# Causal attention on one core: another order of TensorE's work in the later half of a turn

**Trace summary.** One profiled execution on the slowest core, in us unless ns is written; L12 is line 12 of the kernel. 1 busy time (PEld: TensorE's weight loads), 2 busy tenths in 40 slices (PEclk: granted clock), 3 DMA queues, 4 the chain that ended last, 5 costly groups with the idle time before them and its releaser, 6 DMA issues.

```text
span 1299.5 us, 21387 instructions
## 1 busy us (share of the span) xinstructions
PE 1008.5 (78%) x6304; PEld 801.4 (62%) x6304; DVE 879.7 (68%) x2078; ACT 709.1 (55%) x1329; POOL 470.0 (36%) x507
## 2 busy tenths in 40 slices
PE   2332114999933898888889983899999999999998
PEld 1332114999932666666666662667677777777776
DVE  4746654777753677777767645676777878786765
ACT  2341212555523566666657641577676767676665
POOL 0255363000047545545453413233333333333333
PEclk9555556999976899999999996899999999999999
DMA  7000011222220010100000000000000000000000
GB/s 222 1 33 24 8 53 55 64 64 62 66 64 15 25 26 17 34 18 26 25 20 23 9 1 1 1 1 9 1 9 1 9 2 8 1 9 9 1 9 9
DMA packets 56574, 33.53 MB, mean 26 GB/s; under 512 B 16128, under 2 KB 54432, under 8 KB 56480
## 3 DMA queue, kind: packets, MB, share of 16 engines
q1 hardware_dynamic: 52384, 23.96, 6.7%
q0 software_dynamic: 4096, 8.40, 2.2%
HBM read 20.73 MB, written 11.60 MB: 25 GB/s over the span
## 4 chain that ended last, share of the span: by engine, by line
PE 67%; DVE 12%; ACT 8%; issue 7%; POOL 3%; DMA 1%; SPq 1%; another core or an unknown queue 1%; DVEq 0%; POOLq 0%; ACTq 0%
PE ps L1803 5%; PE ps L1782 4%; PE ps L1805 4%; PE ps L1804 4%; PE ps L1783 4%; PE ps L1784 4%; PE ps L1791 4%; PE ps L1567 3%; DVE nm L1237 3%; PE ps L1626 2%; PE ps L1608 2%; ACT pt L778 2%; PE ps L1533 2%; PE ps L1534 2%; PE ps L1514 2%
## 5 line engine op out<-in xcount | busy, mean ns | idle before, releaser
L657 POOL TENSOR_TENSOR hl<-h,hh 128x512 fp32r<-128x512 f32 x128 | 167.6, 1309 | 318.4 <-ACT hh L900 318.4
L1415 DVE TENSOR_TENSOR h<-sg,ps 128x512 f32<-128x512 f32 x256 | 174.0, 680 | 109.7 <-ACT sg L888 108.3
L888 ACT ACTIVATE sg<-ps 128x512 f32<-128x512 f32 x256 | 152.9, 597 | 99.9 <-PE ps L1784 99.0
L900 ACT ACTIVATE hh<-h 128x512 fp32r<-128x512 f32 (+1 forms) x264 | 165.2, 626 | 13.8 <-DVE h L1415 13.2
L1237 DVE TENSOR_REDUCE nm<-ps 128x4 f32<-128x512 f32 (+1 forms) x128 | 116.6, 953 | 41.6 <-PE ps L1608 41.2
L1791 PE MATMUL ps<-cwT,selr 128*128 128x512 f32 x256 | 103.3, 404 | 16.6 <-DVE h L1415 16.5
L1803 PE MATMUL ps<-hh,wh 128*128 128x512 f32 x256 | 102.8, 402 | 2.5 <-POOL hl L657 1.0
L1782 PE MATMUL ps<-xh,wh 128*128 128x512 f32 x256 | 103.7, 405 | 0.0
L1422 DVE TENSOR_TENSOR hl<-h,hh 128x512 fp32r<-128x512 f32 (+1 forms) x136 | 94.6, 695 | 12.3 <-ACT hh L900 12.3
L1783 PE MATMUL ps<-xl,wh 128*128 128x512 f32 x256 | 101.8, 397 | 0.0
L778 ACT ACTIVATE pt<-ps 128x1536 f32<-128x1536 f32 x64 | 92.4, 1444 | 16.5 <-PE ps L1588 16.5
(11 more groups left out here) (296 smaller groups left out, 2758.7 us busy)
## 6 DMA issues: line engine op xcount, KB each, us to landing
xb<-xs SPq DMA_DIRECT2D x72, 64.0 KB, 1.8
ys<-yb SPq DMA_DIRECT2D x72, 64.0 KB, 1.6
x_res<-in_L_attn_x_dram SPq DMA_DIRECT2D x4, 512.0 KB, 6.3
wst<-in_L_ffn_W_up_dram SPq DMA_DIRECT2D x32, 64.0 KB
wst<-in_L_ffn_W_down_dram SPq DMA_DIRECT2D x32, 64.0 KB
out_dram<-y SPq DMA_DIRECT2D x8, 256.0 KB, 2.3
stg<-in_L_ffn_Wg_dram SPq DMA_DIRECT2D x1, 1584.0 KB, 12.0
stu<-in_L_ffn_Wu_dram SPq DMA_DIRECT2D x1, 1584.0 KB, 16.0
```

The lines of the kernel that those rows point to most:

```text
L657: pool.tensor_tensor(hl4[:, u % 3, :], h4[:, u % 3, :], hh4[:, u % 3, :].bitcast(F32), op=ALU.subtract).then_inc(u_hlp, 1)
L888: act.activation(sg4[r, u % 3, :], bank[u % 3][r, :], ACT.Silu).then_inc(u_sg, 1)
L900: act.activation(hh4[r, u % 3, :], h4[r, u % 3, :], ACT.Copy).then_inc(u_hh, 1)
L1415: dve.tensor_tensor(h4[:, u % 3, :], sg4[:, u % 3, :], bank[3 + u % 2][:, :], op=ALU.mult).then_inc(u_h, 1)
```

**Old kernel.**

- device time, median of 3: 1297.31 us (1297.09 to 1300.96)
- the profiled execution: own time, span of its profile: 1301.28 us, 1299.5 us
- busy in the span: TensorE, VectorE, ScalarE, GpSimd: 1008.5, 879.7, 709.1, 470.0 us
- the 40 us from 580 to 620 us (attention): the same four: 35.51, 29.48, 25.12, 23.24 us
- granted TensorE clock in that stretch: 1.00 of full speed
- one turn, from one first `scores_q` on the chain of waits to the next: 571.30 to 594.31 us: 23.0 us

**Task.**

```python
def _L1_attn_ref(x, Wk, Wq, Wv, Wu, kln_w, kln_b, qln_w, qln_b):
    b, t, e = x.shape                      # 16, 256, 128
    h = HEADS                              # 16
    s = e // h                             # 8
    k = (x @ Wk.T).reshape(b, t, h, s)
    q = (x @ Wq.T).reshape(b, t, h, s)
    v = (x @ Wv.T).reshape(b, t, h, s)
    k = _ln(k, kln_w, kln_b)
    q = _ln(q, qln_w, qln_b)
    scalefactor = 1.0 / np.sqrt(s).astype(np.float32)
    dot = jnp.einsum('bqhs,bkhs->bhqk', q, k) * scalefactor
    causal = jnp.triu(jnp.ones((t, t), dtype=bool), k=1)
    dot = jnp.where(causal, -jnp.inf, dot)
    attn = jax.nn.softmax(dot, axis=-1)
    out = jnp.einsum('bhqk,bkhs->bqhs', attn, v).reshape(b, t, e)
    return out @ Wu.T
...
x = x + _L1_attn_ref(_layernorm(x, axis=-1), ...)
```

**Change tried.** On TensorE, `scores_q(1)` goes ahead of the second `with_maxima`, `scores_q(2)` ahead of `values(2)`, `scores_k(3)` ahead of the turning of the normalized output, and `scores_q(3)` ahead of the first `with_maxima` of the next sequence. On VectorE, `maxima(2)` goes ahead of `attended(1)`, and the copy of the first half of `q2T` goes away; ScalarE makes it, behind `exp(3)`. On ScalarE, `exp(1)` goes ahead of the second copy of the projections, and the two spreadings of the normalized keys and queries (`doubled`) part: the keys' stays ahead of `exp(3)`, the queries' goes behind `out_copy(3)`.

```diff
@@ ScalarE
-                def q2_copy(b):
-                    act.wait_ge(c_T2, 2 * b + 2)
-                    act.activation(q2T[:, 2:4, :].rearrange("p g t -> p (g t)"), bank[7], ACT.Copy).then_inc(c_q2, 1)
+                def q2_copy(b, c):
+                    act.wait_ge(c_T2, 2 * b + c + 1)
+                    act.activation(q2T[:, 2 * c:2 * c + 2, :].rearrange("p g t -> p (g t)"), bank[7], ACT.Copy).then_inc(
+                        c_q2 if c else c_q2d, 1)
...
+                def doubled(n, dst, c, again):
+                    act.wait_ge(c_wb, b2 * 2 + n)
+                    act.activation(dst[:, p, :, :, 0:S], heads4(nq[:, 0, :, :], c), ACT.Copy).then_inc(c_nh, 1)
+                    act.activation(dst[:, p, :, :, again:again + S], heads4(nq[:, 0, :, :], c), ACT.Copy).then_inc(c_dup, 1)
...
                 squares(0)
+                exp(1)
                 z_copy(1)
                 squares(1)
-                exp(1)
                 out_copy(0)
                 if E:
-                    q2_copy(i)
+                    q2_copy(i, 1)
                 out_copy(1)
...
                 exp(2)
                 out_copy(2)
+                if isinstance(i, int) and i == -2:
+                    act.wait_ge(c_const, 4)
+                if P1:
+                    doubled(1, ks, 1, 2 * S)
                 if F:
                     act.wait_ge(c_F3, i)
                     act.activation(ooT[:, :, :], bank[7][:, 0:2 * P].rearrange("p (u t) -> p u t", u=2),
                                    ACT.Copy).then_inc(c_F4, 1)
...
-                    for n, dst, c, again in ((1, ks, 1, 2 * S), (2, qs, 0, S)):
-                        act.wait_ge(c_wb, b2 * 2 + n)
...
-                exp(3)
-                out_copy(3)
+                exp(3)
+                if M:
+                    q2_copy(b1, 0)
+                out_copy(3)
+                if P1:
+                    doubled(2, qs, 0, S)
@@ VectorE
                 attended(0)
+                maxima(2)
                 attended(1)
-                maxima(2)
-                if M:
-                    q2_copy(b1)
                 maxima(3)
@@ TensorE
                 values(0)
+                scores_q(1)
                 if E:
...
                     with_maxima(p, i, 1)
-                scores_q(1)
                 values(1)
                 scores_k(2)
                 att_T(0)
+                scores_q(2)
                 values(2)
                 att_T(1)
-                scores_q(2)
+                scores_k(3)
                 if F:
                     pe.wait_ge(c_F2, 2 * i)
...
-                scores_k(3)
+                scores_q(3)
                 if M:
...
                     with_maxima(1 - p, b1, 0)
-                scores_q(3)
                 values(3)
```

More of the change, by code:

```diff
@@ L839, in act_turn @@
                                    ACT.Copy).then_inc(c_F4, 1)
-                if isinstance(i, int) and i == -2:
-                    act.wait_ge(c_const, 4)
+                exp(3)
+                if M:
+                    q2_copy(b1, 0)
+                out_copy(3)
                 if P1:
-                    for n, dst, c, again in ((1, ks, 1, 2 * S), (2, qs, 0, S)):
-                        act.wait_ge(c_wb, b2 * 2 + n)
-                        act.activation(dst[:, p, :, :, 0:S], heads4(nq[:, 0, :, :], c), ACT.Copy).then_inc(c_nh, 1)
-                        act.activation(dst[:, p, :, :, again:again + S], heads4(nq[:, 0, :, :], c), ACT.Copy).then_inc(c_dup, 1)
-                exp(3)
-                out_copy(3)
+                    doubled(2, qs, 0, S)
             turns(act_turn, act)
@@ L1238, in maxima @@
                         ins.then_inc(c_mx, 1)
-                def q2_copy(b):
-                    dve.wait_ge(c_T2, 2 * b + 1)
-                    dve.tensor_copy(q2T[:, 0:2, :].rearrange("p g t -> p (g t)"), bank[7]).then_inc(c_q2d, 1)
                 def place_maxima(c):
```

**Outcome.** Faster: a run takes 2.4% less time than it did.

The changed kernel takes 1266.93 us (median, 1263.89 to 1269.26) against 1297.46 us for the kernel before; the ratio is 0.9755, with a 95% interval of 0.974 to 0.977. That is 30.5 us less, twice the 15 us that were predicted and more than the 26 us that the prediction gave as a ceiling. The profiled execution took 1267.63 us, with a span of 1265.9 us. Between the two profiled executions, whose spans differ by 33.6 us, all of the difference lies in the attention: its first copy of the keys starts at 408.35 us of the span before and at 408.40 us after, its last exponential at 785.02 us before and at 750.93 us after.

The account below looks back on a forecast made before the run. The prediction took TensorE to set the pace in the attention turns; waits of 1.1 and 0.65 us covered, less 0.7 us, left about 1.05 us a turn, some 15 us: 1282 us, between 1271 and 1292.

Parts of the forecast that it names:

- the 26 us that the prediction gave as a ceiling: Attention turns: gain if both covered TensorE waits went altogether, 15 x 1.1 + 14 x 0.65 = 26 us.
- the wait for the third exponential: TensorE before the third values: 1.1 us a turn, to be covered by about 1.2 us of third query scores.
- the one for the fourth maxima: TensorE before turning the next keys: 0.65 us a turn, mostly covered by putting the last query scores ahead.
- the 0.7 us a turn that was taken off: Estimated cost: last exponential behind the later turned-output copy; GpSimd's 0.74 us query low parts ending close to TensorE's need.
- the wait for the copied queries stays: Head of the next turn: TensorE's 0.75 us wait for the copy of the turned queries was to remain.
- The queries' late spreading: ScalarE copies query tops after the last output copy, so GpSimd's low parts end late; counted within the 0.7 us cost.

**Why the prediction was right in direction and wrong in size.**

**What the gain is.** In the attention turns TensorE was busy for 35.5 of 40 us and is now busy for 39.3; a turn takes 20.6 us instead of 23.0 us. No work of TensorE was taken away. The kernel went from 1297.46 to 1266.93 us (ratio 0.9755).

**The main cause is an order of work on three engines that pays in full only together: TensorE's and VectorE's order in the later half of the turn, together with ScalarE's two spreadings (the copies that write the normalized keys and queries into their tiles) put on either side of the fourth exponential.** With the later half reordered and the spreadings left as they were, the kernel took 1302.2 us against 1302.32 us before (ratio 0.9999). With the spreadings moved as well it took 1274.56 us (0.9793). The change's first half adds the rest, some 5 us, to 0.9755. Single parts were worth little or less than nothing: the third scores of the queries ahead of the third values gave a ratio of 1.0008, the fourth scores ahead with the copy on ScalarE 1.006, the queries' spreading moved alone 0.9949. Both spreadings moved under TensorE's old order were not run.

**Right: the two waits that were named.** The prediction said that the wait for the third exponential (1.1 us a turn) and the one for the fourth maxima (0.65 us) would be covered. In the changed kernel they fell from 13.4 and 7.1 us to 2.4 and 1.9 us over 300 us of the trace, and nearly all that is left of the first row is the fourth exponential. But it took them for separate terms, and they are not: with the first covered alone, TensorE waited 11.3 us for the second normalization instead; with the second covered alone, it waited 5 us more for the third maxima.

**Wrong: the 0.7 us a turn that was taken off.** The prediction reckoned that the last exponential would stand behind the copy of the turned output, which comes later after the change, and that the queries' low parts, which GpSimd makes out of ScalarE's late copies, would be ready only about when TensorE wants them. Both came about, and cost little. In one turn of the changed kernel the scores were there at 528.53 us, and the exponential began 0.56 us later, right behind that copy (timeline: start us, us, engine, line, what; in brackets idle time and releaser):

```profile
528.81 0.38 ACT L848 ACTIVATE ooT<-ps 128x256 f32<-128x256 f32 x1 [1.10 <-PE ps L1712]
...
529.09 1.45 ACT L778 ACTIVATE pt<-ps 128x1536 f32<-128x1536 f32 x1
...
530.59 0.64 PE L1625 MATMUL ps<-pt,vp 128*9 128x256 f32 x8 [0.17 <-ACT pt L778]
```

The values waited for it for only 0.17 us, because TensorE had the fourth scores of the queries and the turning of the maxima to do first. Over the 300 us, the wait for exponentials is 0.18 us a turn (2.4 / 13). The low parts were ready 0.14 us before the queries were turned (533.15 and 533.29 us); that turning came 0.18 us later than before (1.34 instead of 1.16 us after the start of the turning of the keys), at the expense of a wait that followed anyway. So the term was mis-sized: about 0.2 us instead of 0.7 us. It would have been too small if both spreadings had stayed between that copy and the exponential: with the rest of the later half reordered, the values then waited 1.39 us in most turns, 15.0 us over the same stretch. The change moves the keys' spreading ahead of that copy and the queries' behind the last output copy.

**Wrong: "the wait for the copied queries stays".** Its row fell from 8.3 to 0.4 us, or to 2.3 us with the 1.9 us that the profile calls "issue" ahead of the same matmul. Most of the wait was a delay that had another cause. Before, GpSimd issued four gathers for a later batch at the head of most turns, and in nine turns the copies of the keys on ScalarE and VectorE began only as the third issue ended, 0.5 us after the turned keys were there; the queries' copy stands behind them. In such a turn 5.12 to 5.36 us passed from the turning of the keys to the first scores of the queries, and 4.64 us in turns without the delay; in the changed kernel it is 4.65 us in nearly every turn. The queries' late spreading, which the prediction entered as a cost, delays GpSimd's low parts and with them the gathers behind them, until the copies have begun. With that spreading moved alone, the kernel took 1296.28 us against 1302.12 us, and a turn 22.53 us against 23.02 us; with the gathers moved alone, the copies began 0.5 us earlier, too, though the gathers then did harm elsewhere and the kernel took 1311.77 us.

**The sum.** The prediction came to some 15 us. The deduction, at about 0.2 us a turn instead of 0.7 us, gives back some 7 us; the delay beside the gathers, 0.5 us in nine turns, gives 5 us; and the change's first half, for which the prediction had put nothing, gives 5 us. As an estimate from these numbers that is some 32 us, where the medians differ by 30.5 us and the spans of the two profiled executions by 33.6 us.

**What the spreadings' place is worth, and what is open.** The 27.6 us that it is worth with the later half reordered were not parted by a run of their own, but the last turns of the traces, which have no gathers, part them roughly. With the spreadings as before, a turn took 23.2 to 23.4 us beside gathers and 22.0 us without; with the spreadings moved, 20.87 us either way. So some 1.3 us a turn came with the gathers beside the head of the turn, and 1.1 us without them, close to what the wait for the fourth exponential lost (1.39 to 0.17 us). Why a gather holds the copies is open. The Trainium skill, "Perfetto Trace Analysis", section "Optimization Strategies", says to work on the engines that block the critical path when the matmul engine is idle. The traces agree, with an addition: the engine that a wait names (VectorE for the maxima, ScalarE for the exponential) had to be taken together with the one that would be named next, for the 13.4 us of waits that went when the third exponential was covered alone came back as 11.3 us before another instruction.

**What to carry to other kernels.**

In a software pipeline of in-order engines, a row of waits is a price only if nothing else would end last in its place: ask for each wait that is covered what the engine meets next, and whether that is ready by then. Where a reorder moves a producer later on one engine, look at what is queued behind it on the others; here the place of four small copies decided between 0 and 27 us. And when a copy starts later than its named releaser ends, look at what the other engines were doing in that gap before calling the gap fixed. A row of waits that falls is not yet a gain, either: a wait can go on under another name, so look at whether the turn became shorter.

**What the runs showed of the hardware that was not expected.**

Copies on ScalarE and VectorE that wait for TensorE can begin late while GpSimd is issuing indirect gathers. In the kernel before, nine of the 16 first copies of the keys began 0.50 to 0.75 us after the matmuls they wait for had ended, each within 0.05 us of the end of a gather's issue that was under way as the matmuls ended: at 567.88 us where the issue ended at 567.89 us and the matmuls at 567.33 us. The other seven began 0.03 or 0.04 us after the matmuls. In the changed kernel, in that kernel without its first half, and in those with only the queries' spreading or only the gathers moved, the gathers come behind these copies once the pipeline is filled, and all 64 first copies began within 0.05 us of the matmuls' end. TensorE itself went on in that time. The end of an issue is no general rule for the start: with the later half reordered and the spreadings as before, four of the ten late copies began in the middle of the third issue, and one copy was on time (615.78 us, matmuls until 615.75 us) though an issue ran from 615.42 to 616.38 us.

Small VectorE copies beside GpSimd were slower as well: the cast of the maxima took 0.41 us at 566.24 us, beside a gather's issue, 0.59 us at 556.43 us, beside one of GpSimd's own products and no gather, and 0.18 us at 704.07 us, where GpSimd did neither. The Trainium skill, "SBUF — State Buffer", section "Who interferes with whom", says that VectorE and GpSimd share a port pair and that one of them can block the other for a whole instruction, which fits the slow casts; it also says that PE and ACT never wait on anyone, and ScalarE's late start does not fit that, if the cause is a port at all. By what path ScalarE is held (the port, or a late signal from TensorE) was not tried.

TensorE's granted clock fell in the kernel with the gathers in mid-turn. There TensorE stood idle for 1.92 us ahead of the third values, which began at 564.92 us, and the clock was half, 1.2 of 2.4 GHz, for some microseconds after (busy times of PE, PEld, DVE, ACT and POOL by stretch, then the granted clock, DMA):

```profile
562.00:564.00 2.00, 1.00 (x8) 0.77 (x7) 1.57 (x6) 1.46 (x4) 0.60 (x1) 1.00 0.12 33
564.00:566.00 2.00, 1.08 (x16) 0.51 (x16) 0.00 (x0) 0.86 (x1) 1.84 (x4) 0.80 0.01 4
566.00:568.00 2.00, 2.00 (x12) 1.29 (x8) 0.55 (x2) 0.39 (x1) 1.77 (x4) 0.50 0.00 0
568.00:570.00 2.00, 2.00 (x15) 1.53 (x14) 0.84 (x2) 0.62 (x3) 0.00 (x0) 0.84 0.00 0
```

That turn took 24.96 us from one first copy of the keys to the next (550.65 to 575.61 us), the one before it 23.2 us (527.45 to 550.65 us), with a wait of 1.76 us in the same place and no fall of the clock. So of the 1.76 us that the turn took longer, 0.16 us are the longer wait. Of that kernel's 12 waits of 1.69 to 2.10 us ahead of the third values, three were followed by such a fall (2.10, 1.92 and 1.73 us) and nine were not, among them one of 2.08 us; what decides it stays open. In the kernel before and in the changed one the granted clock was 1.00 in every 40 us stretch from 460 to 700 us.
